# A decoder block on one Trainium2 chip: the second feed-forward weight matrix is staged in other buffers and quantised later, and the written-out order of steps is laid anew

## The chip, the cores and the metric

The kernel runs on all 8 cores of one Trainium2 chip. Each core takes one of the 8 sequences of the batch and runs the same program on it; nothing is exchanged between cores. The metric is the device time of the slowest core in microseconds (us), as the median of 3 runs.

## The reference

For each sequence of 256 tokens with 256 features, in float32:

```python
for i in range(2):                       # two Mamba layers
    h = layernorm(x, ln_w[i], ln_b[i])
    x = mamba(h, ...) + x                # convolution, silu, projections, softplus,
                                         # h_t = exp(dt*A)*h_(t-1) + dt*B*x_t over 16 states
y = layernorm(x_in + layernorm(x))       # both norms, residual
y = layernorm(y + attention(y, ctx, mask))   # 16 heads of 16
h = bit_linear(y, w1)                    # activations to 127 levels, weights to -1, 0, 1
h = silu(depthwise_conv1d(h))            # 3 taps over the tokens
out = layernorm(y + bit_linear(h, w2))

def weight_quant(w):
    scale = 1.0 / clip(mean(abs(w)), 1e-5)
    return clip(round(w * scale), -1, 1) / scale
```

The change touches where the raw `w2` (256x1024) waits and when `weight_quant` of it is computed. All that the kernel computes stays as it was.

## The kernel before, in words

The two Mamba layers are cut into two tiles of 128 tokens each, so there are four visits (v = 0 to 3: layer 0 tile 0, layer 0 tile 1, layer 1 tile 0, layer 1 tile 1). A visit has 16 units (s = 0 to 15). For each unit, ScalarE computes the decays with four exponentials (`unit_decay`, L1064), an input is formed by TensorE for even s and by GpSimd for odd s (`unit_input`, L719 and L1584), VectorE scans (`scan`, L1222), GpSimd multiplies the states by C (`weigh`, L1609; for s = 11, 13 and 15 VectorE does it, L1244), and TensorE adds the product into PSUM (`add_unit`, L744). The products lie in a ring of 3 buffers, so `weigh` of a unit waits until the unit three before it has been added. GpSimd's input of unit s waits for the scan of unit s-4.

Before the units of a visit come projections, a convolution, silu (`silus`), `project_rows`, `copy_rows`, a trip of the B and C rows through DRAM (L583 to L594, on SyncE's queue), `softplus`, `scale_x` and `turn_dtx`; after them `gate`, `turn_gated`, `project_out` and `add_out`. The attention and the feed-forward part of tile 0 overlap the end of visit 3; the rest follows it.

One list, `ORDER` (L82), gives the order of the steps; each engine runs its own steps in that order and waits at semaphores. It is written out by hand or by a planner; the file holds only the list.

The feed-forward weights are loaded at the start (L571) into the state buffer, which is not full in visit 0: `w[0]` in slots 4 to 7 and `w[1]` in slots 12 to 15 (L281). Units 0 to 7 write other slots. Unit 8 writes slot 4 and unit 9 slot 12, so both matrices have to be quantised by then: `scan` has a wait for that at unit 8 (L1225). The quantising is done by VectorE: `sum_weights` (L1277) for both, a mean (`mean_weights`), and three passes over 2048 columns for each matrix (`quantise_weights`, L1291), the last of which writes the bf16 matrix `wq[k]` that the matmuls of the feed-forward part read. `wq[1]` is read by `linear_2` alone (L949), near the end. The turned probabilities `pT` (L317) are four buffers of 512 columns, first written by `copy_probs(0, 0)` (L1126) in visit 3.

## Time and profile before

| | |
|---|---|
| median of 3 runs | 233.36 us (233.02 to 236.48) |
| the profiled execution | 233.03 us |
| its span, slowest core (core 0) | 231.3 us |
| spans of the 8 cores | 228.2 to 231.3 us |
| busy in the span: TensorE, VectorE, ScalarE, GpSimd | 78%, 72%, 67%, 58% |
| chain that ended last, by engine: GpSimd, TensorE, ScalarE, VectorE, issue | 24%, 24%, 17%, 15%, 14% |
| visit 0: first scan to gate | 25.11 to 67.78 us |
| visit 1: first scan to gate | 68.39 to 99.85 us |
| visit 2: first scan to gate | 101.03 to 127.97 us (its first two scans ran ahead, from 96.95 us) |
| visit 3: first scan to gate | 129.32 to 164.57 us |

The span is the time from the first to the last instruction of the slowest core; the execution's own time has 1.73 us around it. PE is TensorE's matmul, PEld its weight load, DVE is VectorE, ACT ScalarE, POOL GpSimd, SPq the SyncE queue. A row of a trace in order of time gives the start, how long it took (for "x3" from the first's start to the last's end), the engine, the line, what was written from what, and in square brackets how long the engine had idled before it and what ended that.

### The profile page before, as it was taken

To read this page: it belongs to the slowest core of one execution; us is meant where nothing else is said; L and a number is where in the kernel's file an instruction comes from. 1 tells how busy PE (TensorE), PEld (TensorE's weight loads), DVE (VectorE), ACT (ScalarE), POOL (GpSimd) and SP (SyncE) were. 2 spreads that over 40 slices of the span, in tenths; PEclk is the share of its full clock that TensorE was granted. 3 is DMA by queue.
4 is the path that set the end of the run, shared out by engine and by line. 5 is a ranking of instruction groups with operands and counts; after the bars stand their busy time and mean duration, and the time that the engine had idled before them with its cause. 6 is when DMAs were issued, how large, how long until landed. Compare 5 with 4: busy or idle time off the path is not lost.

```text
span 231.3 us, 3645 instructions; the slowest of 8 cores (228.2 to 231.3 us)
## 1 busy us (share of the span) xinstructions
PE 180.1 (78%) x1187; PEld 141.5 (61%) x1187; DVE 167.6 (72%) x256; ACT 154.4 (67%) x451; POOL 134.0 (58%) x155
## 2 busy tenths in 40 slices
...
DMA packets 7462, 17.13 MB, mean 74 GB/s; under 512 B 866, under 2 KB 4850, under 8 KB 6804
## 3 DMA queue, kind: packets, MB, share of 16 engines
...
q8 instruction: 9, 0.15, 0.3%
...
HBM read 16.58 MB, written 0.33 MB: 73 GB/s over the span
## 4 chain that ended last, share of the span: by engine, by line
POOL 24%; PE 24%; ACT 17%; DVE 15%; issue 14%; DMA 4%; SPq 1%; POOLq 1%; ACTq 0%; DVEq 0%
POOL weighted L1618 14%; POOL u_sb L1594 7%; DMA dtw<-in_dtw 4%; ACT d_ps L1076 3%; DVE state L1240 3%; ACT decay L1076 3%; PE y_ps L753 2%; PE d_ps L924 2%; ACT c_rows L1122 2%; PE bank L682 2%; DVE state L1449 2%; ACT L1012 2%; PE bank L657 2%; POOL ln_rstd L1632 2%; PE y_ps L673 2%
## 5 line engine op out<-in xcount | busy, mean ns | idle before, releaser
L1618 POOL TENSOR_TENSOR weighted<-state,c_rows 128x512 f32<-128x512 f32 x52 | 66.7, 1305 | 7.6 <-PE y_ps L753 6.7
L1594 POOL TENSOR_TENSOR u_sb<-dtx,b_rows 128x512 f32<-128x512 f32 x32 | 44.2, 1393 | 21.7 <-DMA b_rows<-bc_rows_dram 18.2
L1240 DVE TENSOR_TENSOR_SCAN state<-decay,u_ps 128x512 f32<-128x512 f32 x32 | 38.4, 1199 | 6.0 <-issue 2.9
L1240 DVE TENSOR_TENSOR_SCAN state<-d_ps,u_sb 128x512 f32<-128x512 f32 x32 | 38.7, 1210 | 5.2 <-POOL u_sb L1594 2.8
L1076 ACT ACTIVATE decay<-dt,negA 128x127 f32<-128x127 f32 x128 | 40.5, 391 | 0.6 <-DVE state L1240 0.6
L1076 ACT ACTIVATE d_ps<-dt,negA 128x127 f32<-128x127 f32 x128 | 39.4, 358 | 0.7 <-DVE state L1240 0.6
L1632 POOL TENSOR_TENSOR ln_rstd<-ln_var,minus_half 128x1 f32<-128x1 f32 x8 | 4.9, 607 | 59.8 <-DVE ln_var L1317 59.8
L753 PE MATMUL y_ps<-ident,weighted 128*128 128x128 f32 x256 | 35.9, 281 | 4.0 <-POOL weighted L1618 2.6
L732 PE MATMUL u_ps<-b_diag,dtxT 128*128 128x256 f32 x128 | 34.2, 396 | 4.2 <-DVE state L1240 3.6
L753 PEld LDWEIGHTS y_ps<-ident,weighted 128*128 128x128 f32 x256 | 29.3, 144 | 9.6 <-POOL weighted L1618 5.4
L732 PEld LDWEIGHTS u_ps<-b_diag,dtxT 128*128 128x128 f32 x128 | 22.7, 195 | 8.0 <-DVE state L1240 2.7
L657 PE MATMUL bank<-conv_in,conv_diag 128*128 128x128 f32 x128 | 15.4, 276 | 0.8 <-ACT conv_in L1006 0.8
L657 PEld LDWEIGHTS bank<-conv_in,conv_diag 128*128 128x128 f32 x128 | 14.9, 192 | 1.3 <-issue 1.1
L1253 DVE TENSOR_TENSOR weighted<-state,c_rows 128x512 f32<-128x512 f32 x12 | 12.7, 1066 | 2.2 <-PE y_ps L753 2.2
L1122 ACT ACTIVATE c_rows<-bank,negmax 128x256 f32<-128x256 f32 x20 | 9.2, 472 | 4.3 <-DVE negmax L1363 4.3
L1212 DVE TENSOR_TENSOR b_diag<-ident,bank 128x1024 f32<-128x1024 f32 x4 | 4.9, 1214 | 8.6 <-PE bank L689 8.6
L643 PEld LDWEIGHTS bank<-hT,w_in 128*128 128x128 f32 x64 | 8.4, 206 | 0.9 <-ACT hT L999 0.6
L643 PE MATMUL bank<-hT,w_in 128*128 128x128 f32 x64 | 8.8, 292 | 0.0
L1363 DVE TENSOR_REDUCE negmax<-bank 128x2 f32<-128x512 f32 x10 | 6.4, 676 | 2.2 <-PE bank L841 2.2
L673 PE MATMUL y_ps<-w_mix,hT 128*128 128x512 f32 x16 | 7.6, 599 | 0.0
L850 PE MATMUL bank<-ident,c_rows 128*128 128x128 f32 x40 | 6.9, 312 | 0.8 <-ACT c_rows L1122 0.8
L864 PE MATMUL y_ps<-pT,vx 128*32 128x128 f32 x128 | 7.3, 312 | 0.2 <-ACT pT L1131 0.2
(215 smaller groups left out, 331.7 us busy)
## 6 DMA issues: line engine op xcount, KB each, us to landing
...
```

The costliest lines, as they stand in the source:

```text
L643: mm = pe.matmul(half_bank(half)[:, e % 2 * W:(e % 2 + 1) * W], w_in[layer(v)][:, k * E + e * P:k * E + (e + 1) * P], hT[:, k, :], start=( ...
L657: mm = pe.matmul(half_bank(half)[:, e % 2 * W:(e % 2 + 1) * W], conv_diag[:, e * CONV + c, :], conv_in[layer(v)][:, e, tile(v) * W + c:til ...
L673: mm = pe.matmul(y_ps[v % 2][:, :], hT[:, k, :], w_mix[layer(v)][:, W_Z + k * E:W_Z + (k + 1) * E], start=(k == 0), stop=(k == KD - 1))
L732: mm = pe.matmul(u_ps[g % 2][:, e * 2 * W:(e + 1) * 2 * W], dtxT[v % 2][:, (chunk(s) + e) * P:(chunk(s) + e + 1) * P], b_diag[v % 2][:, 2 ...
L753: mm = pe.matmul(y_ps[v % 2][:, (chunk(s) + e) * P:(chunk(s) + e + 1) * P], weighted[g % RING][:, e, n, :], ident[:, :], start=False, stop ...
L1076: a = nc.scalar.activation((decay if on_pe(s) else d_ps)[g // 2 % DECAYS][:, e, n, 1:], dt[v % 2][:, chunk(s) + e, 1:], ACT.Exp, scale=neg ...
L1122: a = nc.scalar.activation(probs[i % AHEAD][:, h, :], pair_bank(t, u)[:, h * L:(h + 1) * L], ACT.Exp, bias=negmax[i % AHEAD][:, h:h + 1], ...
L1240: nc.vector.tensor_tensor_scan(state[:, slot(s), :, :].rearrange("p c l -> p (c l)"), (decay if on_pe(s) else d_ps)[g // 2 % DECAYS][:, :, ...
L1253: nc.vector.tensor_tensor(weighted[g % RING][:, :, :, :], state[:, slot(s), :, :].rearrange("p (e n) l -> p e n l", e=2), c_rows[v % 2][:, ...
L1594: nc.gpsimd.tensor_tensor(u_sb[g % 2][:, :, :, :], dtx[v % 2][:, chunk(s):chunk(s) + 2, :].unsqueeze(2).to_broadcast([P, 2, 2, W]), b_rows ...
L1618: nc.gpsimd.tensor_tensor(weighted[g % RING][:, :, :, :], state[:, slot(s), :, :].rearrange("p (e n) l -> p e n l", e=2), c_rows[v % 2][:, ...
L1632: nc.gpsimd.tensor_tensor(ln_rstd[:, k, t:t + 1], ln_var[:, k, t:t + 1], minus_half[:, :], ALU.pow).then_inc(ln_rstd_ready[k], 1)
```

## The change

`w[1]` moves from slots 12 to 15 of `state` into the four `pT` buffers, which become one tensor `turned`. The first write of a turned probability waits for the quantised matrix, and the wait at unit 8 asks for the first matrix only. The list `ORDER` holds the same 711 steps in another order.

```diff
-    w = [state_words[:, (2 * k + 1) * W_FFN:(2 * k + 2) * W_FFN] for k in range(2)]
...
-    pT = [sb(f"pT{k}", [P, 2, TILES, P]) for k in range(AHEAD)]
+    turned = sb("turned", [P, AHEAD, 2, TILES, P])
+    pT = [turned[:, k] for k in range(AHEAD)]
+    w = [state_words[:, W_FFN:2 * W_FFN], turned[:, :, :, :, :].rearrange("p u h k q -> p (u h k q)")]
...
                 act.wait_ge(pT_ready, i + 1)
+                if i == 0:
+                    act.wait_ge(wq_ready, 2)
...
                 if g == UNITS_N // 2:
-                    ve.wait_ge(wq_ready, 2)
+                    ve.wait_ge(wq_ready, 1)
```

The order of VectorE's steps, where it differs most (`q` is `quantise_weights`):

```
before: sum 0, sum 1, copy_z 0, scan(0,0), mask_off, mean, q(0,0), q(0,1), q(1,0), scan(0,1), scan(0,2), q(0,2),
        scan(0,3) .. scan(0,6), q(1,1), scale_x 1, b_diagonals 1, q(1,2), scan(0,7) .. scan(0,15), weigh(0,11),
        copy_z 1, weigh(0,13), weigh(0,15), gate 0
after:  sum 0, sum 1, scan(0,0), copy_z 0, mean, q(0,0), q(0,1), scan(0,1), q(0,2), mask_off, scan(0,2) .. scan(0,5),
        b_diagonals 1, scale_x 1, copy_z 1, scan(0,6) .. scan(0,14), weigh(0,11), weigh(0,13), scan(0,15), weigh(0,15), gate 0
        q(1,0) between scan(1,10) and scan(1,11); q(1,1) between scan(2,11) and scan(2,12);
        q(1,2) between weigh(2,15) and gate 2
```

Other moves that the prediction speaks of:

```
GpSimd, start:      before tap_diagonals 0, root 0, tap_diagonals 1, 2, 3, root 1
                    after  tap_diagonals 0, root 0, root 1, tap_diagonals 1, 2, 3
ScalarE, start:     before copy_hT 0, copy_x(0,0) ..        after  copy_hT 0, normalise 1, copy_x(0,0) ..
TensorE, visit 0:   before project_rows 0, project_z 0, turn_rows 0, project_dt 0
                    after  project_rows 0, turn_rows 0, project_dt 0, project_z 0; skip 0 now just ahead of add_unit(0,0)
ScalarE, visit 0:   unit_decay(0,6) from ahead of silus 1 to behind softplus 1
GpSimd, visit 0:    before weigh 3, input 7, input 9, first_exponents, carry_over, weigh 4
                    after  weigh 3, weigh 4, first_exponents, input 7, input 9, weigh 5
GpSimd:             offset_x 0 from behind carry_over(3,0) into visit 2, behind weigh(2,7)
TensorE, visit 1:   unit_input(1,10), add_unit(1,3), (1,4) from behind convolve 2 to ahead of it
ScalarE, visit 3:   before first_decays, copy_dtxT, unit_decay(3,0); after unit_decay(3,0), copy_dtxT, first_decays
VectorE, visit 3:   scan(3,4) ahead of norm_f 0, scan(3,5) ahead of norm_1 0
TensorE, visit 3:   add_unit(3,1), (3,2) from behind turn_q 0 to ahead of it
GpSimd, visit 3:    unit_input(3,7) from ahead of root_f 0 to ahead of root_1 0
VectorE, tail:      norm_2 0 from ahead of maximum(1,0) to behind maximum(1,3)
```

## Rows read from the trace of the kernel before

**Rows 1.** Stretches of 10 us: us, busy (xinstructions) by engine, clock, DMA share, GB/s.
```profile
50.00:60.00 10.00, 7.16 (x42) 5.60 (x41) 9.06 (x9) 10.00 (x35) 10.00 (x10) 1.00 0.61 231
...
80.00:90.00 10.00, 10.00 (x81) 9.32 (x81) 6.96 (x7) 8.47 (x21) 9.98 (x11) 1.00 0.01 2
```

**Rows 2.** POOL in order of time, visit 0.
```profile
28.78 3.48 POOL L1594 TENSOR_TENSOR u_sb<-dtx,b_rows 128x512 f32<-128x512 f32 x2 [18.16 <-DMA b_rows<-bc_rows_dram]
35.74 1.27 POOL L1594 TENSOR_TENSOR u_sb<-dtx,b_rows 128x512 f32<-128x512 f32 x1 [3.49 <-DVE state L1240]
36.97 4.70 POOL L1618 TENSOR_TENSOR weighted<-state,c_rows 128x512 f32<-128x512 f32 x3
41.96 1.27 POOL L1618 TENSOR_TENSOR weighted<-state,c_rows 128x512 f32<-128x512 f32 x1 [0.29 <-PE y_ps L753]
...
48.80 3.74 POOL L1618 TENSOR_TENSOR weighted<-state,c_rows 128x512 f32<-128x512 f32 x3
...
64.17 1.27 POOL L1618 TENSOR_TENSOR weighted<-state,c_rows 128x512 f32<-128x512 f32 x1 [1.80 <-PE y_ps L753]
65.40 2.95 POOL L1594 TENSOR_TENSOR u_sb<-dtx,b_rows 128x512 f32<-128x512 f32 x2
```

**Rows 3.** DVE in order of time, visit 0, the last one visit 1.
```profile
26.68 0.69 DVE L1308 TENSOR_REDUCE keep<-off 128x2 f32<-128x512 bf16 x1
...
33.26 1.27 DVE L1294 TENSOR_SCALAR state<-state,w_recip 128x2048 f32<-128x2048 f32 x1
...
42.49 1.82 DVE L1297 TENSOR_SCALAR state<-state 128x2048 f32<-128x2048 f32 x1
...
47.53 1.22 DVE L1300 TENSOR_SCALAR ffn_wq<-state 128x2048 bf16<-128x2048 f32 x1
...
59.86 3.06 DVE L1253 TENSOR_TENSOR weighted<-state,c_rows 128x512 f32<-128x512 f32 x1
...
95.05 0.67 DVE L1253 TENSOR_TENSOR weighted<-state,c_rows 128x512 f32<-128x512 f32 x1
```

**Rows 4.** The start: POOL in order of time.
```profile
6.09 3.04 POOL L1561 TENSOR_TENSOR conv_diag<-ident,w_in 128x512 f32<-128x512 f32 x3
9.79 0.55 POOL L1553 TENSOR_TENSOR rstd<-var_eps,minus_half 128x1 f32<-128x1 f32 x1 [0.66 <-DVE var_eps L1205]
```

**Rows 5.** The start: ACT and PE in order of time, then a stretch of 2 us.
```profile
14.03 1.14 ACT L1015 ACTIVATE xc<-bank,w_mix 128x128 f32<-128x128 f32 x4
...
10.42 3.74 PE L657 MATMUL bank<-conv_in,conv_diag 128*128 128x128 f32 x32
...
27.08 1.05 PE L716 MATMUL y_ps<-skip_diag,xc 128*128 128x128 f32 x8
...
22.00:24.00 2.00, 2.00 (x7) 1.64 (x6) 2.00 (x2) 1.54 (x5) 0.00 (x0) 0.50 0.00 0
```

**Rows 6.** DVE in order of time, a scan of visit 1 and one of visit 2.
```profile
85.28 1.22 DVE L1240 TENSOR_TENSOR_SCAN state<-decay,u_ps 128x512 f32<-128x512 f32 x1 [2.88 <-issue]
...
115.68 1.22 DVE L1240 TENSOR_TENSOR_SCAN state<-decay,u_ps 128x512 f32<-128x512 f32 x1 [1.47 <-POOL weighted L1618]
```

**Rows 7.** From visit 2 to 3: ACT and DVE in order of time.
```profile
127.10 0.26 ACT L1061 ACTIVATE first_decay<-first_decay 128x64 f32<-128x64 f32 x1
...
127.97 0.69 DVE L1269 TENSOR_TENSOR gated<-y_ps,zs 128x512 f32<-128x512 f32 x1 [0.75 <-PE y_ps L753]
129.32 1.22 DVE L1240 TENSOR_TENSOR_SCAN state<-decay,u_ps 128x512 f32<-128x512 f32 x1 [0.66 <-PE u_ps L739]
```

**Rows 8.** Visit 3: POOL in order of time.
```profile
140.57 0.55 POOL L1632 TENSOR_TENSOR ln_rstd<-ln_var,minus_half 128x1 f32<-128x1 f32 x1 [1.23 <-DVE ln_var L1317]
...
143.71 2.50 POOL L1618 TENSOR_TENSOR weighted<-state,c_rows 128x512 f32<-128x512 f32 x2 [1.22 <-PE y_ps L753]
```

**Rows 9.** The tail: DVE in order of time.
```profile
179.41 0.41 DVE L1321 TENSOR_SCALAR b_rows<-b_rows,ln_mean,ln_rstd 128x256 f32<-128x256 f32 x1 [0.66 <-POOL ln_rstd L1632]
179.74 1.28 DVE L1363 TENSOR_REDUCE negmax<-d_ps 128x2 f32<-128x512 f32 x2
```

More of the change, by code:

```diff
@@ L98 @@
-    ("silu_z", 0), ("scan", 0, 6), ("weigh", 0, 3), ("unit_input", 0, 8), ("quantise_weights", 1, 1),
-    ("unit_input", 0, 7), ("add_unit", 0, 2), ("softplus", 1), ("add_unit", 0, 3), ("unit_input", 0, 10),
-    ("scale_x", 1), ("turn_rows", 1), ("unit_decay", 0, 7), ("unit_input", 0, 9), ("b_diagonals", 1),
-    ("negative_A", 1), ("quantise_weights", 1, 2), ("first_exponents", 1), ("turn_dtx", 1), ("project_z", 1),
-    ("first_decays", 1), ("unit_decay", 0, 8), ("carry_over", 1, 0), ("scan", 0, 7), ("weigh", 0, 4),
@@ L128 @@
-    ("softplus", 2), ("add_unit", 1, 8), ("unit_input", 1, 14), ("scale_x", 2), ("weigh", 1, 10),
-    ("unit_decay", 1, 13), ("weigh", 1, 11), ("turn_dtx", 2), ("add_unit", 1, 9), ("project_z", 2),
-    ("unit_decay", 1, 14), ("weigh", 1, 12), ("scan", 1, 13), ("unit_decay", 1, 15), ("scan", 1, 14),
-    ("unit_input", 1, 15), ("add_unit", 1, 10), ("copy_dtxT", 2), ("add_unit", 1, 11), ("weigh", 1, 13),
-    ("unit_decay", 2, 0), ("unit_input", 2, 0), ("add_carry", 1, 15), ("weigh", 1, 14), ("scan", 1, 15),
@@ L153 @@
-    ("first_exponents", 3), ("weigh", 2, 15), ("turn_dtx", 3), ("first_decays", 3), ("add_unit", 2, 15),
-    ("copy_dtxT", 3), ("carry_over", 3, 0), ("offset_x", 0), ("gate", 2), ("unit_decay", 3, 0), ("unit_input", 3, 0),
-    ("unit_input", 3, 1), ("unit_decay", 3, 1), ("unit_input", 3, 2), ("scan", 3, 0), ("add_carry", 3, 1),
-    ("unit_input", 3, 3), ("unit_decay", 3, 2), ("turn_gated", 2), ("scan", 3, 1), ("copy_gated", 2),
-    ("add_carry", 3, 3), ("carry_over", 3, 1), ("unit_decay", 3, 3), ("scan", 3, 2), ("unit_input", 3, 5),
@@ L173 @@
[L173 to L176 removed]
+    ("tap_diagonals", 0, 0), ("statistics", 0), ("root", 0), ("normalise", 0), ("turn_x", 0), ("statistics", 1),
@@ new lines @@
+    ("copy_hT", 0), ("root", 1), ("project_x", 0, 0), ("tap_diagonals", 0, 1), ("normalise", 1), ("project_x", 0, 1),
+    ("copy_x", 0, 0), ("tap_diagonals", 0, 2), ("convolve", 0, 0), ("copy_x", 0, 1), ("negative_A", 0),
+    ("tap_diagonals", 0, 3), ("silus", 0), ("convolve", 0, 1), ("project_rows", 0), ("copy_rows", 0),
+    ("turn_rows", 0), ("project_dt", 0), ("b_diagonals", 0), ("project_z", 0), ("softplus", 0), ("scale_x", 0),
+    ("sum_weights", 0), ("turn_dtx", 0), ("copy_dtxT", 0), ("turn_x", 1), ("unit_input", 0, 0), ("sum_weights", 1),
@@ new lines @@
+    ("unit_input", 0, 5), ("unit_input", 0, 2), ("silus", 1), ("mask_off",), ("unit_input", 0, 4), ("weigh", 0, 0),
+    ("scan", 0, 2), ("project_rows", 1), ("weigh", 0, 1), ("skip", 0), ("copy_rows", 1), ("scan", 0, 3),
+    ("silu_z", 0), ("add_unit", 0, 0), ("weigh", 0, 2), ("add_unit", 0, 1), ("scan", 0, 4), ("project_dt", 1),
+    ("weigh", 0, 3), ("turn_rows", 1), ("scan", 0, 5), ("project_z", 1), ("softplus", 1), ("weigh", 0, 4),
+    ("b_diagonals", 1), ("unit_decay", 0, 6), ("first_exponents", 1), ("add_unit", 0, 2), ("unit_input", 0, 7),
@@ new lines @@
+    ("convolve", 2, 1), ("silus", 2), ("add_carry", 1, 13), ("weigh", 1, 5), ("scan", 1, 11), ("unit_input", 1, 12),
+    ("weigh", 1, 6), ("silu_z", 1), ("add_unit", 1, 5), ("weigh", 1, 7), ("scan", 1, 12), ("project_rows", 2),
+    ("project_z", 2), ("weigh", 1, 8), ("copy_rows", 2), ("scan", 1, 13), ("turn_rows", 2), ("add_unit", 1, 6),
+    ("b_diagonals", 2), ("project_dt", 2), ("weigh", 1, 9), ("add_unit", 1, 7), ("softplus", 2), ("add_unit", 1, 8),
+    ("weigh", 1, 10), ("add_unit", 1, 9), ("scale_x", 2), ("unit_input", 1, 14), ("unit_input", 1, 15),
```

176 lines of the change are left out of this document (87 added, 89 removed).

## The prediction, made before the changed kernel was run

> **What bounds the kernel now.** I read the stretches of 10 us first. GpSimd is busy 10.00 and 9.98 of 10 us in the two shown [rows 1], one of visit 0 and one of visit 1; no other engine keeps that up outside the tail. Next GpSimd in order of time [rows 2]: it gets its B rows at 28.78, after 18.16 us of idling, waits 3.49 us for scan(0,1), and from 35.74 runs nearly without a gap to the inputs of visit 1 at 65.40. The reader is to see that in visit 0 GpSimd's start, its stalls and what stretches its instructions set the pace. Then VectorE over the same time [rows 3], for where the passes over w2 sit. Last the turn from visit 2 to 3 [rows 7], visit 3 [rows 8] and the tail [rows 9], where GpSimd is not full and a chain through several engines decides.
>
> **Two engines in each other's way.** Three `weigh` products take 3.74 us undisturbed (48.80) and 4.70 us where the third pass over w1 falls among them: 0.96 us more [rows 2]. In the other direction, VectorE's product at 59.86 lasts 3.06 us [rows 3]; it overlaps GpSimd's products, and the next add releases GpSimd only after 1.80 us of idling [rows 2]. The passes over w2 took 1.27, 1.82 and 1.22 us [rows 3]. So a pass that falls on a full GpSimd costs it up to about a pass; one that falls on an idle one costs it nothing. The first pass over w2 (33.26) lay inside GpSimd's wait of 3.49 us and cost it no execution time, only a later scan(0,1).
> The Trainium skill (SBUF — State Buffer, "Who interferes with whom") says the two share a port pair as an exclusive lock: whichever starts first holds it for its whole instruction. The 0.96 us above agrees. That rule speaks against the change, since it moves w2's passes into visits where GpSimd is full; a rival below carries it.
>
> **Part 1, the start.** `root 1` now stands ahead of three of the four tap products. It could start only at 9.79, as it waits for VectorE; the three products take 3.04 us [rows 4]. With its 0.55 and a short product behind it, they now run from about 10.6 to 13.7 instead of 6.09 to 9.13. The second half of the convolution needs the last one: half of 3.74 us, 1.9 us, gives 15.6 instead of 14.2 [rows 5]. ScalarE's four silus (14.03, 1.14 us [rows 5]) then end near 16.4 instead of 15.2: +1.2 us. `project_z 0` moved behind `project_dt` gives a part back ahead of softplus and takes it again ahead of `turn_dtx`: +1.0 us at scan(0,0) and at `mean_weights`. The B rows are not later: the store was issued at 17 us, but the transfers ahead of it kept the DMA engines busy to about 20, and from 22 to 24 they moved nothing [rows 5]: the load of the B rows, which waits for the store to land, had not begun. A store issued 1.2 us later still falls behind the same transfers. If that cover were gone, it would cost up to 1.2 us.
>
> **Part 2, visit 0.** q(1,0) leaves the front of scan(0,1): its row starts at 33.26 and lasts 1.27 us, the scan followed at once [rows 3], so -1.2; with the start's +1.0 the scan comes 0.2 us earlier. `mask_off` now stands between scan(0,1) and scan(0,2), with q(0,2). It takes about 1.2 us: it begins when the scan of 25.11 ends, at 26.3, and its longest instruction ends at 27.4 [rows 3]. So scan(0,2) comes near 38.0. GpSimd has an input and two products to do before it needs that scan, about 35.5 to 39.3, so it is nearly hidden. The next anchor is the first add, which holds weigh(0,3) at 41.96 [rows 2]. ScalarE reaches silus 1 one unit of decays (1.2 us) earlier, but `skip 0`, 1.05 us [rows 5], now stands ahead of that add: 41.5, -0.4 us. From there to `input(0,15)` GpSimd has 14 instructions at 3.74/3 = 1.25 us (17.5) and a `first_exponents` of 0.3, and of the former stretches only that by `scale_x 1`, an estimate of 0.3: 59.6. Gone are two passes over w2 at 42.49 and 47.53 [rows 3], which cost it about 1.1 and 0.9 us, and a wait for `first_decays`. VectorE's weigh(0,11) then gets in, at worst as late as GpSimd's stream ends, which leaves the 1.80 us stall before weigh(0,14) [rows 2] as it is: 61.4, the product to 62.65, `carry_over`: input(1,1) near 62.9 instead of 65.40 [rows 2]. **-2.5 us.** A new constraint is `unit_decay(0,6)` behind softplus 1: softplus 1 ends near 43.7, its table load near 45.0 and the decays near 46.2, so scan(0,6) is done at 47.4. GpSimd needs it for weigh(0,6) at 48.1: 0.7 us of slack.
>
> **Part 3, visit 1.** q(1,0) lands between scans 10 and 11, where GpSimd is full (9.98 of 10 [rows 1]). Bounds: 0 (it falls where VectorE had idled 2.88 us for scan(1,10) [rows 6]) and 1.82 us, its dearest row [rows 3]. I take the shortest measured stretch on a full GpSimd, rounded up: **+1.1**. The 2.88 us themselves, which go because unit_input(1,10) no longer stands behind the convolution, I cost at nothing: GpSimd's work covers them.
>
> **Part 4, visit 2.** q(1,1) lands just before scan(2,12), where VectorE idled 1.47 us for a product of GpSimd [rows 6]. VectorE hides it; GpSimd pays up to one pass: bounds 0 and 1.82, **+1.1** again. `offset_x` (0.73 us of GpSimd) goes into this visit; the end of the visit runs through ScalarE's silu and softplus, so nothing.
>
> **Part 5, visit 2 to 3.** q(1,2), 1.22 us [rows 3], lands in front of `gate 2`, where VectorE idled 0.75 us, with another 0.66 before scan(3,0) [rows 7]. Together 1.41: hidden. But `unit_decay(3,0)`, 1.2 us, now goes ahead of first_decays, which was at 127.10 [rows 7], so the carry arrives later and scan(3,0) is near 130.0 instead of 129.32 [rows 7]. Bounds 0 and 1.2, **+0.5**. The new wait of `copy_probs(0,0)` costs nothing: q(1,2) ends near 129, the copy came 20 us later; behind it on ScalarE are only decays.
>
> **Part 6, visit 3.** GpSimd idled 1.23 us in front of root_1 and 1.22 us for adds that stood behind turn_q 0 on TensorE [rows 8]. The new order fills the first with input(3,7) and puts the adds first. Bounds 0 (VectorE sets the pace instead) and -2.4; **-1.2**, one of the two.
>
> **Part 7, the tail.** The first maximum of tile 1 waited behind norm_2, which idled 0.66 us [rows 9]. It now goes first: **-0.6**, on the chain maximum, exponentials, copies that the tail follows.
>
> **Sum.** -2.5 + 1.1 + 1.1 + 0.5 - 1.2 - 0.6 = -1.6 us, on the profiled execution's 233.03 us (span 231.3 and 1.73 around it) 231.4. The median shown is 0.33 above that execution: 231.7 us. The best ends give -2.5 + 0 + 0 + 0 - 2.4 - 0.6 = -5.5, 227.9; the worst, 0 in visit 0, 1.82 twice, 1.2, 0 and 0, give +4.8, 238.2.
>
> **Rivals.**
> *The passes are free and the new order flows better* (0.25). For it: VectorE has idle time where two of the three land [rows 6, 7], and a pass could fall into a gap of GpSimd. Against: GpSimd's full stretches. With both parts of visit 3 and another 1 us from visit 0 (the stall of 1.80 halved), -5.5 - 0.9 = -6.4, about 227.
> *Visit 0 stalls anew, slower than before* (0.15). unit_decay(0,6) behind softplus 1: the slack of 0.7 us rests on silus 1 coming earlier than before. If silus 1 or softplus 1 are later than before instead of earlier, by the start's 1.2 us plus the lost 1.2 of mask_off, scans 6 and 7 come after GpSimd needs them; GpSimd then waits 1 to 2 us per unit over two units. It decides when scan(0,6) starts later than 46.9. Price: the -2.5 is lost and +3 comes, 231.7 + 5.5 = 237.2; with a DMA start 1.2 later, 238.4.
> *Each pass blocks both engines* (0.15). VectorE's pass waits until GpSimd's product ends, and then holds GpSimd for its own length, while the scans behind it wait. By rows: one product of VectorE took 3.06 us where the same took 0.67 at 95.05 [rows 3], so 2.4 us can go to such waiting; at 2.4 instead of 1.1, twice, +2.6: 234.3. For it: the pass at 42.49 took 1.82. Against: none of the three took more. The Trainium skill's lock (SBUF — State Buffer, "Who interferes with whom") lets whoever issues first block the other for the full instruction, which would make this the rule and not the exception.
> The forecast itself: 0.45.
>
> **Numbers.** 231.7 us; range 227 to 237, which leaves out the far ends of the first and second rival, together under 2 in 10. A measurement of this kernel tells about 2%, 4.7 us, from no change: faster means under 228.7, slower over 238.0. Faster: most of the first rival, 0.18 with a little of the forecast's tail. Slower: the top of the second and third, 0.09. Within: 0.73.
>
> **What would show it.** Right: GpSimd's first input of visit 1 at 62 to 64; three silus-related times at the start 1 us later; GpSimd's product next to each pass over w2 1 us longer; scan(3,0) no more than 2 us earlier than 129.3 less what visits 0 to 2 gained; the first maximum of tile 1 right behind the moments. Wrong: the B rows landing after 29.5; a stall of GpSimd for scan(0,6) or (0,7); an input of visit 1 later than 65; passes of over 2 us on VectorE; a tail (gate 3 to the end, 66.7 us) that changes by more than 1 us.

## The result, and the profile after

The changed kernel took 238.36 us (median of 4 runs, 236.85 to 245.32) against 233.19 for the kernel before on the same chip: a ratio of 1.0185 with a 95% interval of 1.0141 to 1.0229. It is slower, by more than the interval, though not clearly by the 2% that the prediction took as the mark of a change. The forecast was 231.7 us with a range up to 237.0; the result lies outside it. The ratios here leave out slow executions, in which one die ran slower than the other at a lower clock, or which stand more than 1.5% above the kernel's fastest (two of the four above, and the profiled ones of e9, e14 and e15), so this one rests on 236.85, 237.21 and 237.74 us, of which two are outside the range as well.

The cores first: the view by core of the changed kernel's profiled execution (237.21 us), with the span and the mean granted clock of four of them (the other four: 228.9 to 231.6 us):

```profile
core 0: 235.5 us, clock 0.888
core 1: 232.4 us, clock 0.901
core 2: 226.8 us, clock 0.942
core 3: 227.8 us, clock 0.943
```

The kernel's time is that of its slowest core. Over the three executions behind the ratio the median core took 229.9 us and the slowest 235.5; in those of the kernel before, 229.6 and 231.6. So the typical core has hardly changed, and the slowest core is behind it by 5.6 us instead of 2. The question is twofold: why the typical core won nothing, and what makes one core late.

To cut the time in stages I use the moment at which VectorE starts `gate(v)`, the product that closes visit v: the work that must precede it, the passes apart, is the same in both orders for gate 0 and nearly so for gate 2 (one product of GpSimd more in the new order). Medians over the 8 cores of the profiled execution, lowest and highest in brackets. The first column has some noise: twelve profiled executions with the same steps up to gate 0 put its median anywhere from 61.4 to 63.3. The other columns repeat within 0.1 to 0.3 us.

| kernel | gate 0 | gate 0 to 2 | gate 2 to 3 |
|---|---|---|---|
| before | 66.5 (63.9 to 67.8) | 60.2 (60.2 to 60.3) | 36.4 (35.6 to 37.7) |
| after | 62.6 (60.5 to 64.8) | 64.7 (64.6 to 69.6) | 37.3 (36.9 to 39.4) |

**Visit 0** of after, GpSimd in order of time (start, length, operation), core 0; it answers to [rows 2]:

```profile
27.60 2.49 POOL L1596 TENSOR_TENSOR u_sb<-dtx,b_rows 128x512 f32<-128x512 f32 x2 [14.72 <-DMA b_rows<-bc_rows_dram]
...
40.66 2.49 POOL L1620 TENSOR_TENSOR weighted<-state,c_rows 128x512 f32<-128x512 f32 x2 [0.47 <-PE y_ps L753]
...
61.62 2.50 POOL L1596 TENSOR_TENSOR u_sb<-dtx,b_rows 128x512 f32<-128x512 f32 x2
```

The inputs of visit 1 start at 61.62 instead of 65.40 [rows 2]; the forecast had 62.9. weigh(0,3) starts at 40.66 where 41.5 was forecast. The gain of visit 0 is real and larger than forecast.

**The late core.** VectorE of core 0 and of core 1 at the second pass over w2 (L1299, q(1,1)), then GpSimd of core 0 over the same time:

```profile
112.11 1.20 DVE L1242 TENSOR_TENSOR_SCAN state<-d_ps,u_sb 128x512 f32<-128x512 f32 x1
113.23 8.14 DVE L1299 TENSOR_SCALAR turned<-turned 128x2048 f32<-128x2048 f32 x1
121.29 1.21 DVE L1242 TENSOR_TENSOR_SCAN state<-decay,u_ps 128x512 f32<-128x512 f32 x1
```

```profile
113.22 1.32 DVE L1299 TENSOR_SCALAR turned<-turned 128x2048 f32<-128x2048 f32 x1
114.47 1.21 DVE L1242 TENSOR_TENSOR_SCAN state<-decay,u_ps 128x512 f32<-128x512 f32 x1
```

```profile
110.96 2.51 POOL L1620 TENSOR_TENSOR weighted<-state,c_rows 128x512 f32<-128x512 f32 x2
113.43 0.73 POOL L1629 TENSOR_TENSOR x<-x,rows 128x256 f32<-128x256 f32 x1
114.11 2.50 POOL L1596 TENSOR_TENSOR u_sb<-dtx,b_rows 128x512 f32<-128x512 f32 x2
116.57 3.71 POOL L1620 TENSOR_TENSOR weighted<-state,c_rows 128x512 f32<-128x512 f32 x3
122.64 1.27 POOL L1620 TENSOR_TENSOR weighted<-state,c_rows 128x512 f32<-128x512 f32 x1 [2.36 <-DVE state L1242]
```

The same pass takes 8.14 us on core 0 and 1.32 on core 1. On core 0 GpSimd runs six instructions without a gap, at their undisturbed length (the small one in 0.73 us), until it has no more work at 120.28. The pass ends at 121.37, 1.1 us later, so it can have gone through only then. GpSimd in turn had stopped for want of a scan that stands behind the pass, hence its 2.36 us of idling. On core 1 the pass gets in when GpSimd's product ends, and it is the small product that stretches, to 1.71 us:

```profile
113.42 1.71 POOL L1629 TENSOR_TENSOR x<-x,rows 128x256 f32<-128x256 f32 x1
```

Gate 2 comes at 132.68 on core 0, at 127.71 on core 1.

**Visit 3.** TensorE on core 1, then stretches of 4 us (busy time by engine; PEclk is the number behind POOL's):

```profile
137.69 0.28 PE L739 MATMUL u_ps<-carry,ident 128*128 128x4 f32 x2
142.55 0.66 PE L810 MATMUL y_ps<-ident,b_diag 128*128 128x128 f32 x2 [4.58 <-DVE b_diag L1323]
...
147.46 2.08 PE L838 MATMUL bank<-kx,dtxT 32*128 32x512 f32 x4
149.47 1.03 PE L841 MATMUL bank<-off,masked 128*128 128x512 bf16 x2
```

```profile
136.00:140.00 4.00, 1.97 (x12) 1.70 (x10) 3.76 (x7) 1.35 (x5) 3.86 (x8) 1.00 0.00 0
140.00:144.00 4.00, 0.89 (x3) 0.55 (x4) 3.96 (x4) 1.54 (x5) 3.53 (x3) 0.76 0.00 0
144.00:148.00 4.00, 4.00 (x18) 3.63 (x20) 3.03 (x3) 2.14 (x8) 2.00 (x4) 0.50 0.00 0
148.00:152.00 4.00, 4.00 (x10) 1.81 (x7) 1.88 (x3) 2.89 (x11) 3.26 (x3) 0.50 0.00 0
```

```profile
150.12 1.29 DVE L1365 TENSOR_REDUCE negmax<-bank 128x2 f32<-128x512 f32 x2 [3.09 <-PE bank L841]
```

TensorE waits 4.58 us in `turn_q(0)` (L810) for the normalised query rows (L1323). Late in the wait its granted clock falls to 0.50, the lower of the two levels (1.2 GHz), and stays there for 10.2 us, to 152.3. TensorE is then the full engine, and VectorE waits 3.09 us for the first scores. All 8 cores have this wait, of 4.57 to 4.65 us. The core with the longest low stretch, core 1, is the slowest from gate 2 to gate 3 (39.4 us); the one with the shortest, core 6 with 3.5 us, is the fastest (36.9); the other six have about 6.8 us and 37.0 to 37.8.

The kernel before is not free of this. TensorE of its core 0:

```profile
138.35 1.13 PE L732 MATMUL u_ps<-b_diag,dtxT 128*128 128x256 f32 x4 [2.28 <-DVE state L1240]
142.78 0.41 PE L810 MATMUL y_ps<-ident,b_diag 128*128 128x128 f32 x2 [1.75 <-DVE b_diag L1321]
```

There TensorE waits twice, 2.28 us in `unit_input(3,8)` for scan(3,4) and 1.75 us in `turn_q(0)`, with `skip(3)` and an add between, and the clock stays at 1.00. Five of the other cores have the low clock for 3.4 to 6.8 us, from within the first of the two waits or 0.6 us behind it; their work is then slower and fills the second. The new order puts scan(3,4) ahead of `norm_f 0` and takes `skip(3)` away from between: the first wait goes, and the second becomes 4.58 us.

### The profile page after: what moved, and what is told of

Same layout as the page of the kernel before. It is cut to its first block, busy times and chain, and to the rows that moved or that the text cites. A ratio compares the mean times of both kernels' runs of the same rounds, so it can differ in the third digit from the quotient of the medians.

```text
span 235.5 us, 3646 instructions; the slowest of 8 cores (226.8 to 235.5 us)
## 1 busy us (share of the span) xinstructions
PE 183.6 (78%) x1187; PEld 143.9 (61%) x1187; DVE 175.2 (74%) x256; ACT 154.4 (66%) x451; POOL 132.9 (56%) x155
## 4 chain that ended last, share of the span: by engine, by line
PE 31%; ACT 26%; POOL 14%; DVE 14%; issue 10%; DMA 3%; SPq 1%; POOLq 0%; ACTq 0%; DVEq 0%
POOL weighted L1620 8%; ACT d_ps L1076 8%; ACT decay L1076 7%; PE y_ps L753 5%; POOL u_sb L1596 4%; PE y_ps L673 3%; DVE state L1242 3%; ACT c_rows L1122 3%; DMA x<-in_x 3%; PE u_ps L732 2%; PE d_ps L924 2%; PE bank L657 2%; DVE state L1451 2%; ACT L1012 2%; PE u_ps L954 2%
## 5 line engine op out<-in xcount | busy, mean ns | idle before, releaser
L1596 POOL TENSOR_TENSOR u_sb<-dtx,b_rows 128x512 f32<-128x512 f32 x32 | 43.3, 1364 | 22.2 <-DMA b_rows<-bc_rows_dram 14.7
L753 PE MATMUL y_ps<-ident,weighted 128*128 128x128 f32 x256 | 37.8, 294 | 5.7 <-DVE weighted L1255 3.0
L1076 ACT ACTIVATE d_ps<-dt,negA 128x127 f32<-128x127 f32 x128 | 39.4, 357 | 2.4 <-DVE state L1242 2.4
L1242 DVE TENSOR_TENSOR_SCAN state<-decay,u_ps 128x512 f32<-128x512 f32 x32 | 38.5, 1204 | 3.1 <-ACT decay L1076 2.3
L753 PEld LDWEIGHTS y_ps<-ident,weighted 128*128 128x128 f32 x256 | 31.7, 153 | 9.9 <-POOL weighted L1620 4.5
L732 PE MATMUL u_ps<-b_diag,dtxT 128*128 128x256 f32 x128 | 32.7, 385 | 1.9 <-ACT dtxT L1056 1.1
L657 PEld LDWEIGHTS bank<-conv_in,conv_diag 128*128 128x128 f32 x128 | 14.8, 192 | 0.7 <-POOL conv_diag L1563 0.5
L1255 DVE TENSOR_TENSOR weighted<-state,c_rows 128x512 f32<-128x512 f32 x12 | 13.6, 1154 | 0.6 <-PE y_ps L753 0.4
L673 PE MATMUL y_ps<-w_mix,hT 128*128 128x512 f32 x16 | 9.5, 726 | 0.0
L643 PEld LDWEIGHTS bank<-hT,w_in 128*128 128x128 f32 x64 | 7.7, 193 | 1.2 <-ACT hT L999 0.6
L643 PE MATMUL bank<-hT,w_in 128*128 128x128 f32 x64 | 8.1, 277 | 0.2 <-ACT hT L999 0.2
L1299 DVE TENSOR_SCALAR turned<-turned 128x2048 f32<-128x2048 f32 x1 | 8.1, 8142 | 0.0
L777 PE MATMUL bank<-w_out,gT 128*128 128x256 f32 x24 | 5.9, 388 | 2.3 <-ACT gT L1083 2.3
```

The lines of the kernel that those rows point to most:

```text
L643: mm = pe.matmul(half_bank(half)[:, e % 2 * W:(e % 2 + 1) * W], w_in[layer(v)][:, k * E + e * P:k * E + (e + 1) * P], hT[:, k, :], start=( ...
L657: mm = pe.matmul(half_bank(half)[:, e % 2 * W:(e % 2 + 1) * W], conv_diag[:, e * CONV + c, :], conv_in[layer(v)][:, e, tile(v) * W + c:til ...
L673: mm = pe.matmul(y_ps[v % 2][:, :], hT[:, k, :], w_mix[layer(v)][:, W_Z + k * E:W_Z + (k + 1) * E], start=(k == 0), stop=(k == KD - 1))
L732: mm = pe.matmul(u_ps[g % 2][:, e * 2 * W:(e + 1) * 2 * W], dtxT[v % 2][:, (chunk(s) + e) * P:(chunk(s) + e + 1) * P], b_diag[v % 2][:, 2 ...
L753: mm = pe.matmul(y_ps[v % 2][:, (chunk(s) + e) * P:(chunk(s) + e + 1) * P], weighted[g % RING][:, e, n, :], ident[:, :], start=False, stop ...
L1076: a = nc.scalar.activation((decay if on_pe(s) else d_ps)[g // 2 % DECAYS][:, e, n, 1:], dt[v % 2][:, chunk(s) + e, 1:], ACT.Exp, scale=neg ...
```

## Experiments

Three theories stood at the start. **Theory 1**: the pass q(1,1), held out by GpSimd on some core, makes that core and the kernel late. **Theory 2**: the new order costs TensorE's clock in visit 3. **Theory 3**, the rival: the passes cost what they take wherever GpSimd is full, alike on every core. Where only steps of the order were moved, the diff shows the steps.

### e1: the staging alone

```
 ORDER = the order of the kernel before; the code of the kernel after
 (w2 loaded into and scaled in the buffers of turned probabilities)
```

> The kernel before, its order of steps unchanged, but the second matrix is loaded into and scaled in the buffers of turned probabilities, as in the kernel after. Theory 1 (the time of the kernel after is lost where one VectorE pass over a weight, q(1,1) after scan(2,11), is held out by six back-to-back GpSimd instructions on one core) and theory 2 (TensorE's clock falls in visit 3 in the new order) both expect the time of the kernel before, 233 us within 0.5, and a granted clock of 1.0 in 140 to 150 us. Rival (the shared buffers themselves stall: the passes or the transposed probabilities wait for each other) expects 235 or more, with a new wait ahead of the first turned probabilities or of the pass.

Measured: 232.82 us, ratio 0.9969 (0.9927 to 1.0010). Gate 0 at 66.9, gate 0 to 2 60.3, gate 2 to 3 36.7. The buffers cost nothing. The clock in 140 to 150 us was 0.83 to 1.00, lower than I had expected on some cores, as in the kernel before. The whole loss is in the order of steps, the places of the passes included.

### e2, e3, e4: where the passes stand

e2, the new order with the passes back in visit 0:

```diff
 ("quantise_weights", 0, 1),
+("quantise_weights", 1, 0),
...
 ("scan", 0, 5),
+("quantise_weights", 1, 1),
...
+("quantise_weights", 1, 2),
 ("scan", 0, 6),
```

> The kernel after with the three passes over the second matrix put back into visit 0 (the first behind that of the first matrix, the second behind scan(0,5), the third ahead of scan(0,6)), all other steps in the new order. Theory 1: no core has a pass of 8 us, gate 2 comes at 124 to 126 us on every core, and the slowest core ends about 5 us less late; visit 0 loses some of its gain, 2 to 4 us. Sum 234 to 236. Theory 2: the clock in 140 to 150 us stays at 0.6 to 0.8 and gate 2 to gate 3 takes 37 to 39 us as in the kernel after. Rival (the visits that hold the passes pay for them by their own time, 4 us, whatever the place): 237 to 239, nothing gained.

e3, the kernel after with one step moved away from behind scan(2,11):

```diff
-("quantise_weights", 1, 1),
...
+("quantise_weights", 1, 1),
 ("quantise_weights", 1, 2),
```

> The kernel after with one step moved: the pass q(1,1) goes from behind scan(2,11) to directly ahead of q(1,2). Theory 1: the pass of 8 us is gone, all cores reach gate 2 at 125 to 129 us, the slowest core's span falls from 235.5 to about 232, the time to 234. Theory 3 (the pass costs its own 1.3 us and what it delays, at any place in the full visit 2): 237 to 239 as the kernel after. If the starving comes back at the new place, one core has a pass of more than 4 us there and the time stays at 238.

e4, the old order with the passes late:

```diff
 ("scan", 1, 10),
+("quantise_weights", 1, 0),
...
 ("scan", 2, 11),
+("quantise_weights", 1, 1),
...
 ("weigh", 2, 15),
+("quantise_weights", 1, 2),
```

> The order of the kernel before with the three passes over the second matrix moved to where the kernel after has them (behind scan(1,10), behind scan(2,11), behind weigh(2,15)); all else of the order old. The gain of visit 0 (input(1,1) 65.4 to 62 us) should come from the passes' absence, by 3 to 4.5 us. Theory 1: gate 2 at 124 to 128 on most cores; a slowest core later only if a pass is starved, which shows as a pass over 4 us. Theory 2: the clock in 140 to 150 stays 1.0, as in the kernel before, and gate 2 to gate 3 takes 36 to 37 us. Together 230 to 233 without a starved pass, 235 to 238 with one. Rival (full visits pay for the passes with 4 us): 233 to 235 with every core alike.

| kernel | us | ratio | gate 0 | gate 0 to 2 | gate 2 to 3 |
|---|---|---|---|---|---|
| e2 new order, passes early | 239.98 | 1.029 (1.023 to 1.035) | 67.5 | 64.5 (64.5 to 66.5) | 37.4 (37.0 to 39.7) |
| e3 new order, q(1,1) later | 234.51 | 1.004 (1.001 to 1.008) | 61.7 | 65.9 | 37.1 (36.9 to 39.2) |
| e4 old order, passes late | 232.19 | 0.995 (0.992 to 0.998) | 65.6 | 61.7 | 36.1 (35.8 to 37.7) |

Three readings. First, **the passes are not what visits 1 and 2 pay for**. The new order takes 64.5 us from gate 0 to gate 2 with no pass in it (e2) and 64.7 with all three (after): on the typical core they are hidden there, and theory 3 falls for these places. In the old order they cost 1.4 us (61.7 against e1's 60.3). The new order itself costs 4.2 us in these two visits (e2's 64.5 against e1's 60.3). I had expected gate 2 of e2 at 124 to 126 us; it came at 132, and the time was 240 where I had said 234 to 236.

Second, in visit 0 the passes' leaving is worth 4.9 us in the new order (67.5 to 62.6) and 1.3 in the old one (66.9 to 65.6), where I had expected 3 to 4.5. The new order with the passes in it gains nothing (67.5 against e1's 66.9). So neither half gives the gain of visit 0; it takes both.

Third, **theory 1 has the profiled late core, and fits the spread of e3**. In e3 no pass in visits 1 and 2 lasts over 1.6 us, the slowest core is 1.5 us behind the median one instead of 5.6, and the ratio falls from 1.0185 to 1.0044, some 3.3 us, although gate 0 to 2 grew by 1.2 on the typical core, about the pass's own length. That the slowest cores of the executions without a profile had a held-out pass too is inferred. It is not the only source of spread: e6, e11 and e15, without such a pass in their profiles, have their slowest core 3.2 to 3.9 us behind the median one.

### e5, e6, e7, e8: which visit's order

e5 takes the new order up to gate(0) and e4's order behind it; e8 is its complement; e7 changes over at gate(1); e6 is e3 up to gate(2) and the old order behind it.

```
e5:  new .. gate(0) | old, passes late
e7:  new .. gate(1) | old, passes late
e8:  old, no pass .. gate(0) | new (as after)
e6:  e3 .. gate(2) | old
```

> The new order up to gate(0), then the old order with the three passes late (as in the experiment e4). The traces so far put gate 0 at 62.1 us (median core) with the new order and 65.6 with the old one, both without passes in visit 0; gate 0 to gate 2 takes 61.7 us in the old order with the late passes and 64.6 in the new one; gate 2 to gate 3 36.1 and 37.3. If the visits add up, gate 0 comes at 62.1, gate 2 at 123.8, gate 3 at 160, and the time is 229. Rival (the gain of visit 0 is borrowed: what the new order does less of ahead of gate 0 is paid in visit 1 in any order): gate 2 at 126 to 127 and 231.5 to 232.5 as e4.

> The kernel e3 (new order, second pass later) up to gate(2), then the old order of the rest. Theory 2 (the new order of visit 3 leaves TensorE idle in 130 to 140 us, its clock is then granted at 0.57 to 0.83 in 140 to 150 us): the clock in 140 to 150 returns to 0.83 to 1.0, gate 2 to gate 3 falls from 37.2 to 36.3 us, the time from 234.5 to 233.5. Rival (the clock costs nothing because GpSimd is the bound there): gate 2 to gate 3 stays 37, time 234.5.

> The new order up to gate(1), then the old order with the late passes: tells in which of the visits 1 and 2 the new order loses the 2.9 us that it takes longer from gate 0 to gate 2 than the old one. If all of it is lost in visit 1 (scan(2,0), scan(2,1) and two products of GpSimd behind gate(1)): gate 2 at 126.5 to 127.5 as in the kernel after, time 232 to 233. If it is lost in visit 2: gate 1 at 95 and gate 2 at 124, time 229.5.

> The complement of e5: the old order without passes up to gate(0), then the kernel after's order, its place of q(1,1) behind scan(2,11) included. If the visits add up: gate 0 65.6, gate 2 130.2, gate 3 167.5, span 234.5 to 235, time 236.5 without a starved pass. The pass stands in the same place as in the kernel after, so theory 1 has it starved (over 4 us) on some cores by chance of the 10 to 200 ns between GpSimd's end of an instruction and the pass's arrival; then that core ends 3 to 5 us later and the time is 238 to 241. If no core has it in the profile and the time is 238 or more, theory 1 lacks something.

| kernel | us | ratio | gate 0 | gate 0 to 1 | gate 1 to 2 | gate 2 to 3 |
|---|---|---|---|---|---|---|
| e5 | 230.67 | 0.988 (0.984 to 0.992) | 62.2 | 32.9 | 28.7 | 36.0 (35.5 to 36.3) |
| e7 | 233.60 | 1.002 (0.999 to 1.005) | 62.5 | 32.8 | 31.6 | 36.1 (35.6 to 36.5) |
| e8 | 238.97 | 1.021 (1.012 to 1.030) | 65.6 | 32.9 | 31.8 | 37.4 (37.1 to 40.1) |
| e6 | 236.49 | 1.014 (1.007 to 1.021) | 61.7 | 32.8 | 33.1 | 36.9 (36.0 to 37.3) |

The visits add up. e5 keeps the new visit 0 and pays 61.6 us instead of 64.7 for visits 1 and 2, and 36.0 instead of 37.3 for visit 3. It is faster than the one before by 1.2%, which is beyond its interval and short of 2%, and faster than after; its 230.67 is above the 229 that I expected. e5 and e7 differ in the order between gate 0 and gate 1 alone, and reach gate 1 after the same 32.9 us. The 2.9 us show only behind it. VectorE before gate 1, of e5 and then of after, both core 0:

```profile
91.75 1.20 DVE L1241 TENSOR_TENSOR_SCAN state<-decay,u_ps 128x512 f32<-128x512 f32 x1
92.86 0.72 DVE L1254 TENSOR_TENSOR weighted<-state,c_rows 128x512 f32<-128x512 f32 x1
93.50 1.21 DVE L1241 TENSOR_TENSOR_SCAN state<-d_ps,u_sb 128x512 f32<-128x512 f32 x1
94.63 0.66 DVE L1270 TENSOR_TENSOR gated<-y_ps,zs 128x512 f32<-128x512 f32 x1
```

```profile
95.89 0.69 DVE L1271 TENSOR_TENSOR gated<-y_ps,zs 128x512 f32<-128x512 f32 x1 [0.15 <-PE y_ps L753]
96.50 1.21 DVE L1242 TENSOR_TENSOR_SCAN state<-decay,u_ps 128x512 f32<-128x512 f32 x1
97.63 1.20 DVE L1242 TENSOR_TENSOR_SCAN state<-d_ps,u_sb 128x512 f32<-128x512 f32 x1
```

In e5 two scans of visit 2 stand ahead of gate(1), at 91.75 and 93.50; in after they stand behind it. The old order also has a product of GpSimd for visit 2 (input(2,3)) there. So the new order reaches gate 1 no sooner per visit and with less of visit 2 done. GpSimd of e5 and then of e7, both core 0, shows the price:

```profile
91.76 4.30 POOL L1595 TENSOR_TENSOR u_sb<-dtx,b_rows 128x512 f32<-128x512 f32 x3
```

```profile
97.89 1.27 POOL L1595 TENSOR_TENSOR u_sb<-dtx,b_rows 128x512 f32<-128x512 f32 x1 [1.41 <-DVE state L1241]
```

In e5 the inputs (2,1), (2,3) and (2,5) follow each other; in e7 input(2,5) waits 1.41 us for scan(2,1), which now stands behind gate(1). From gate 1 to gate 2 GpSimd is busy 27.71 of 28.73 us in e5 and 29.22 of 31.56 in e7: 1.5 us more work, one input, and 1.3 us more idling, together the 2.8 us by which e7 is longer on this core. The order of visit 2 itself adds little: from e7 to after gate 1 to 2 grows from 31.6 to 31.8. In after the wait is split otherwise (0.4 us ahead of the first product of visit 2, 1.4 in two waits for adds near its end, on core 1). Moving the two scans alone was not tried.

e8 is the miss that taught something: its profiled execution has no held-out pass on any core, and still took 239 us, with cores that needed 39.4 and 40.1 us from gate 2 to gate 3. By my own condition theory 1 then lacks something, and visit 3 is the place. e6 was slower than e3, where I had expected 1 us less: the old order of visit 3 alone does not bring the clock back (0.65 to 0.83 in 140 to 150 us) and saved 0.3 us at gate 3. It has the old tail as well, and its tail took longer, 64.2 us against 63.7 (medians from gate 3 to the end of VectorE); its slowest core (234.9 us) began its scans at 27.64, the others at 24.3 to 26.2. The rest of e6's 2 us stays open.

### e9 to e11: filling TensorE's wait, first try

The loop runs 16 times in e9 and e10, 6 times in e11.

```diff
 pe.wait_ge(gated_ready, VISITS - 1 + t)
+if t == 0:
+    for _ in range(16):
+        pe.matmul(q_bank(t)[0][:, :], ident[:, :], w_out[0][:, 0, :], start=True, stop=True)
 pe.wait_ge(xq_ready, t + 1)
```

> The kernel after with 16 matmuls of 128x256 added on TensorE just ahead of where turn_q(0) waits for the normalised query rows (they write a bank that turn_q overwrites, so the result is unchanged). In the traces so far TensorE waits 4.6 us there in every kernel whose visit 2 is in the new order, at most 2.7 us in the others, and its clock is granted at 0.50 afterwards. Theory 2 (this hole lowers the clock, and the catching-up at half clock makes the scans wait): the clock in 140 to 150 us goes from 0.6 to 0.8 to 0.9 or more, gate 2 to gate 3 falls from 37.3 us (39.4 on the worst core) to 36 on all cores, the time falls by 1 to 3 us from 238.4. Rival (clock lost on other grounds, or the scans wait for GpSimd): gate 2 to gate 3 stays at 37 or grows by what the added matmuls delay. Theory 1: q(1,1) stands in its place of the kernel after; a pass over 4 us is again possible on some core.

> The kernel e3 (q(1,1) directly ahead of q(1,2)) with the same 16 matmuls ahead of turn_q(0)'s wait. If theories 1 and 2 together are all that the kernel after lost on its slowest core: no long pass, clock above 0.9 in 140 to 150, gate 2 to gate 3 36 us, time 233 (e3 had 234.5). Rival for theory 2: 234.5 or more with gate 2 to gate 3 at 37.

> The kernel e5 (new order up to gate 0, old order behind it, passes late), with 6 matmuls of 128x256 ahead of turn_q(0)'s wait, where TensorE waits 0 to 1.75 us there. Theory 2: where the wait is short there is little to win; clock in 130 to 150 us unchanged at 0.83 to 1.0 and the time within 0.7 us of e5's 230.7. If the matmuls come in the way (cores that waited 0): 231.5.

Measured: e9 (on after) 236.73 us, 1.016 (1.005 to 1.027); e10 (on e3) 236.37, 1.013 (1.004 to 1.023); e11 (on e5) 233.35, 1.001 (0.997 to 1.005). The clock did what theory 2 says, 1.00 on all 8 cores in 140 to 150 us, and the spread of visit 3 vanished (38.1 to 38.4 in e9). But the level was too high, and TensorE's row of e10 (core 4) says why:

```profile
136.77 7.15 PE L809 MATMUL y_ps<-w_out,ident 128*128 128x256 f32 x32
143.76 0.38 PE L812 MATMUL y_ps<-ident,b_diag 128*128 128x128 f32 x2
```

I had sized the 16 matmuls at 0.25 us each, by rows whose counts I misread; they took 7.15 us, 0.45 each, in a wait of 4.6. Everything behind came some 2.4 us late. e11 put six (3.40 us) into a wait of at most 1.75 us and lost 2.4 us in visit 3, 38.4 against 36.0.

In e9 the held-out pass came again, at the same step on another core (core 2): 8.14 us, gate 1 to 2 36.8 instead of 31.8. (The expectation of e9 lays the wait to visit 2 in the new order; e6 already had that with a wait of 1.65 to 2.66 us.)

### e12: five passes more

```diff
+def extra_pass(i):
+    ve.wait_ge(quant_step, 3)
+    after(ve, extra_step, i)
+    nc.vector.tensor_scalar(w[1], w[1], 1.0, -1.0, ALU.min, ALU.max).then_inc(extra_step, 1)
```

> The kernel e3 with five more passes of 128x2048 over the second matrix on VectorE (clamping to -1..1 what lies there already, so the result is unchanged), one behind each of scan(2,3), (2,5), (2,7), (2,9) and (2,11), that is 40 passes on 8 cores at the side of GpSimd's full visit 2. Theory 1 (a pass that arrives while GpSimd runs instruction behind instruction can be held out until GpSimd idles, and which of them gets in is decided by chance at GpSimd's boundaries): most passes take 1.2 to 1.6 us, some on some cores 3 to 9 us, and these end as GpSimd goes idle. Rival (such a long pass was a peculiarity of the one place and run): all 40 between 1.2 and 2.3 us. Price if the passes had the path for themselves: 5 times 1.3, time 241; if VectorE has 1 us of slack in the visit for each, 236.

Measured: 239.09 us, 1.028 (1.017 to 1.039). Of the 40 extra passes none lasted over 2.32 us: on each core one of the first two took 2.15 to 2.32, all others 1.20 to 1.29. Five of them added 3.3 us to visit 2 (36.4 against 33.1), 0.66 each. My expectation, some passes of 3 to 9 us, was missed: theory 1 in its general form, that any pass at the side of a full GpSimd may be held out, has nothing for it here. All the cases seen are at one place, behind scan(2,11) in the new order: there, 3 of the 32 passes of the profiled executions of after, e8, e9 and e14 were held out, each for 8.13 or 8.14 us. Even there it did not come in e12, whose fifth extra pass stands at that place and took 1.28 to 1.29 us on all 8 cores. The same step amid the old order (e4, e5, e7, e11, e15) never was held out, in 40; at 3 in 32 some 4 would have been expected, so the place is likely and not proved to matter. What tells the cores apart stays open: on all 32 the pass arrives 0.23 to 0.26 us before GpSimd's instruction ends, on the three held out 0.24 to 0.25. In e12 it arrives 0.20 to 0.21 us before. Varying this distance step by step was not tried.

### e13, e14, e15: the wait filled to size, and where it comes from

> The kernel e3 with 9 matmuls of 128x256 ahead of turn_q(0)'s wait: at 0.45 us each, as 16 of them took 7.15 us in e10, they take 4.0 us of the 4.6 us that TensorE waits there, so nothing behind them is late. Theory 2 (the clock): clock 1.0 in 140 to 150 us, gate 2 to gate 3 at 38.0 less the 2.4 us that 16 came too late, 35.6 to 36.2 on every core (e3: 37.0 to 39.2), time 233. Rival (the clock costs nothing; 16 made no difference beyond their lateness): gate 2 to gate 3 stays 37.0 to 37.6.

> The kernel after with the same 9 matmuls. Theory 2: gate 2 to gate 3 35.6 to 36.2 on every core. Theory 1: whether a core has the pass of 8 us is chance; without one 232 to 233, with one 236 to 237. The difference to e13 is the place of q(1,1) alone.

> New order up to gate 0, old order with late passes up to gate 2 (as e5), the new order behind gate 2: the complement of e6. If the hole ahead of turn_q(0) comes from visit 3's own order, TensorE waits 4 us and more there, the clock falls below 0.83 in 135 to 150 us and gate 2 to gate 3 takes 37 us or more: time 232. If it comes from what visit 2 leaves to do: wait below 2 us, 36 us, time 230.7 as e5.

e13 is e3 and e14 is the kernel after with this; e15 is e5 up to gate(2) and the new order behind it, without the loop:

```diff
-    for _ in range(16):
+    for _ in range(9):
```

TensorE of e13 on core 0, and its stretches; then the same stretches of e3, core 0, which differs from it by the 9 matmuls alone:

```profile
138.31 4.13 PE L809 MATMUL y_ps<-w_out,ident 128*128 128x256 f32 x18
142.96 0.44 PE L812 MATMUL y_ps<-ident,b_diag 128*128 128x128 f32 x2 [0.51 <-DVE b_diag L1325]
```

```profile
140.00:144.00 4.00, 2.92 (x15) 2.08 (x13) 3.96 (x4) 1.62 (x5) 4.00 (x5) 1.00 0.00 0
144.00:148.00 4.00, 4.00 (x25) 2.88 (x26) 4.00 (x5) 2.88 (x10) 1.53 (x4) 1.00 0.00 0
148.00:152.00 4.00, 3.42 (x24) 2.94 (x24) 4.00 (x6) 3.73 (x14) 4.00 (x5) 1.00 0.00 0
```

```profile
140.00:144.00 4.00, 0.55 (x2) 0.29 (x2) 3.96 (x4) 1.24 (x4) 4.00 (x6) 0.74 0.00 0
144.00:148.00 4.00, 3.44 (x16) 3.36 (x16) 3.93 (x4) 1.63 (x6) 1.52 (x2) 0.50 0.00 0
148.00:152.00 4.00, 4.00 (x19) 2.56 (x19) 1.99 (x3) 3.89 (x15) 4.00 (x6) 0.91 0.00 0
```

| kernel | us | ratio | gate 0 to 2 | gate 2 to 3 |
|---|---|---|---|---|
| e13 | 233.84 | 1.0005 (0.996 to 1.005) | 65.9 | 35.8 (35.8 to 35.8) |
| e14 | 234.81 | 1.002 (0.998 to 1.006) | 64.7 (64.6 to 68.8) | 35.9 (35.9 to 36.0) |
| e15 | 233.69 | 0.996 (0.991 to 1.000) | 61.6 | 38.9 (38.5 to 41.0) |

With useless work in the wait, the clock stays at 1.00 and VectorE is busy 4.00 of 4 us in 148 to 152 instead of 1.99. Gate 2 to gate 3 is 35.8 us on all eight cores, where e3 had 36.9 to 39.2: theory 2 is shown, at 1.3 us on the typical core and up to 3.4 on the worst. Of the kernel's time little of that is seen between e3 and e13, 1.004 against 1.0005, within their intervals. On the kernel after, those 9 matmuls alone bring the ratio from 1.0185 to 1.002. This flatters them: in e14's profiled execution core 0 has the held-out pass (8.13 us, gate 1 to 2 36.0 against 31.9), and that run, 236.25 us, is one of four of ten left out of its ratio. By the medians of all runs after stands at 1.022 (238.36 over 233.19) and e14 at 1.006 (234.81 over 233.46). e15 answers the second question: the new order of visit 3 alone makes the wait (4.40 to 4.66 us on every core) and costs 2.9 us against e5's 36.0. A new visit 2 under the old visit 3 (e6) leaves 1.65 to 2.66 us of it and 0.9 us of cost. The two costs do not add up to after's 1.3: what the new visit 2 does ahead of gate 2 for visit 3 (`skip(3)`, the first inputs and decays) is missing in e15.

## Why the prediction missed

**Part 1, the start (+1.0 forecast): right on this core, not in general.** The tap products start at 9.85 and the silus end at 15.65, +0.5 instead of +1.2; scan(0,0) is 1.0 later on core 0, but by the median of the cores it starts at 25.2 in both kernels. The B rows were not later, as forecast: 27.60 against 28.78 [rows 2].

**Part 2, visit 0 (-2.5): right in sign, too small.** -3.8 on core 0, -3.9 in the median. The term for the passes, about 2 us, has no one size: their leaving is worth 1.3 us in the old order (e4 against e1) and 4.9 in the new one (e2 against after). I read their price from the stretches of GpSimd next to them; that the order decides how much the steps behind them lose was not in the sum. The rival of a new stall for scan(0,6) did not occur: the scan started at 45.43, ahead of the 46.9 at which it would decide.

**Parts 3 to 5, visits 1 and 2 (+2.7): too small, and on the wrong ground.** Gate 0 to gate 2 grew by 4.5. The passes took 1.58, 1.32 and 1.21 us and were hidden in the new order; e4 gives 1.4 us for the three in the old one. What I had costed at nothing, the order of everything else in these visits, took 4.2 us. I noted that decays and inputs moved, and looked in [rows 6] for waits that would go; I did not ask how far into visit 2 the work had come when gate(1) was reached. Scans (2,0) and (2,1) had moved behind gate(1), with one input of GpSimd, and that is the step that failed: 2.9 of the 4.2 us come with the order between gates 0 and 1 (e7 against e5), as one input more for GpSimd to do and a wait of it for scan(2,1). The 2.88 us of idling ahead of scan(1,10) [rows 6] went indeed (nothing is left of it on core 0) and brought nothing. The +0.5 ahead of scan(3,0) was wrong in sign: the scan follows gate 2 by 0.9 us on core 1 of after and by 1.35 before [rows 7].

**The rivals.** That the passes are free held in visits 1 and 2 of the new order; that the new order flows better did not. The rival of passes that block both engines had the mechanism and a price of 2.4 us a pass. On one core in some executions VectorE lost 6.8 us, 5.0 of them at gate 2. The prediction took "none of the three took more than 1.82" from one core's rows as the evidence against, where the kernel's time is the maximum over eight; core 2 of the same execution had a pass of 2.10 us. The Trainium skill (SBUF — State Buffer, "Who interferes with whom") has the loser wait until the other's instruction is finished. The trace agrees for the first extra passes of e12: on core 1 one arrived 1.08 us before GpSimd's instruction ended and took 2.16. It goes further at one place, where the loser waited through six more instructions in a row. The signs named under "what would show it", a pass of over 2 us, did appear.

**Part 6, visit 3 (-1.2): wrong in sign.** +0.9 us in the median, up to 3 on a core. GpSimd's two waits of [rows 8] were the visible gaps, and I credited the new order for filling one. The query rows reach TensorE 14.8 us behind gate 2 in both kernels (142.78 less the 127.97 of [rows 7]; 142.55 less 127.71 on core 1 of after). But `skip(3)` now stands ahead of gate 2, and scan(3,4) stands ahead of `norm_f 0`, so that input (3,8) no longer waits 2.28 us for it: TensorE runs out of work earlier. Its wait in `turn_q(0)` was 1.75 us or none before and is 4.6 after. With `skip(3)` early and the rest old (e6) it is at most 2.66, the 1.75 and about the 1.05 us of `skip` [rows 5]; that scan(3,4) opens the rest is read from the trace, and it was not moved alone. The prediction had no term for TensorE's clock, and that is the step that failed here: filling the wait, and so keeping the clock, turned 37.1 us into 35.8 (e3, e13).

**Part 7, the tail (-0.6): right.** 65.8 us from gate 3 to the end on core 0, -0.9, within the 1 us named. By the medians of the cores the seven profiled executions with the old tail have 65.9 to 67.1 us, the ten with the new one 64.4 to 65.8.

So the typical core lost in visits 1 to 3 (+4.5 and +0.9) what it gained in visit 0 and the tail (-3.9 and about -0.9). That is +0.6 us by the stages (+0.3 by the spans) where -1.6 was forecast, with errors that partly cancel. The other 3.6 us are the slowest core's: it is 5.6 us behind the median one instead of 2.0. Two effects that differ from core to core are seen in the profiles, the held-out pass and the length of the low clock; how much each has in the executions without a profile is not shown.
